# Load order, small tables, idle-clock products, zero-point clear, attention end and turns of a two-layer cross-attention and feed-forward kernel

## The diff under test

- Loads: x, then the first wq piece in two halves, the second piece, the context, and so on. The six small tables (norm weights, three index tables, zero points, scales) become two, issued behind the first ring pieces. ScalarE and VectorE follow that order, and ScalarE loads its exponential table at once.
- Idle-clock products: 12 instead of 10 at the start, and 2 or 3 at each wait up to the first key/value product.
- Zero-point clear: one memset of `zs` after slot 0 becomes four, in slots 2 to 5; that of `onehot` goes to slot 1.
- Attention end: the probabilities of unit 6 are scaled by VectorE instead of GpSimd, those of unit 7 are turned in two halves into two banks and copied and multiplied by halves, both last outputs are copied by ScalarE instead of VectorE, and one weight conversion of ScalarE moves one slot later.
- Channel attention: score tiles 0 and 2 are no longer scaled; their turn is a product with a diagonal of the reciprocal sums (ScalarE makes it). Tile 7 is scaled by ScalarE, the other five by GpSimd, none by VectorE. Turns and copies have a new order, with fewer idle-clock products.

```diff
         def sp_first(sp):
+            half = slice(0, PW // 2)
             sp.dma_start(xacc[:, :], x_in).then_inc(s_x, 16)
+            sp.dma_start(piece_raw("q0", 0)[:, half], piece_dram("q0", 0)[:, half]).then_inc(s_raw_first, 16)
+            half = slice(PW // 2, PW)
+            sp.dma_start(piece_raw("q0", 0)[:, half], piece_dram("q0", 0)[:, half]).then_inc(s_raw[0], 16)
+            sp_piece(sp, 1)
             sp.dma_start(xn[:, :].rearrange("p (k b t) -> p k b t", k=KT, b=NB), ctxT_in).then_inc(s_ctxT, 16)
-            for n in range(3):
+            for n in range(2, 4):
                 sp_piece(sp, n)
-            sp.dma_start(normw[:, 0:2], norm_in).then_inc(s_norm, 16)
-            sp_piece(sp, 3)
-            sp.wait_ge(s_const, 4)
...
+            sp.dma_start(row_table[:, :], row_table_in).then_inc(s_idx_in, 16)
             for n in range(4, RING):
                 sp_piece(sp, n)
+            sp.dma_start(z_table[0:z_rows, :], z_table_in).then_inc(s_z_in, 16)
...
         def pe_latents(pe):
             pe.wait_ge(s_const, 3)
-            pe_keep_clock(pe, b_tp, 10)
+            pe_keep_clock(pe, b_tp, 12)
...
             if j == 0:
+                pe_keep_clock(pe, b_tp, 3)
                 pe.wait_ge(s_xlo, 1)
+                pe_keep_clock(pe, b_tp, 2)
...
-                if kt % 2 == 0:
+                if j == 0 and kt == 0:
+                    pe.wait_ge(s_lo_first, 1)
+                elif j == 0 and kt == 1:
+                    pe.wait_ge(s_lo["q0"], 1)
+                elif kt % 2 == 0:
+                    if j == 0:
+                        pe_keep_clock(pe, b_tp, 2)
+                        pe.wait_ge(s_hi["q1"], 1)
+                        pe_keep_clock(pe, b_tp, 3)
                     pe.wait_ge(s_lo[f"q{kt // 2}"], j + 1)
...
         def pe_key_value(pe, j):
             if j == 0:
+                pe_keep_clock(pe, b_tp, 2)
+                pe.wait_ge(s_hi["kv"], 1)
+                pe_keep_clock(pe, b_tp, 2)
                 pe.wait_ge(s_clo, 1)
...
+        def pe_turn_probs_last(pe, b):
+
+            to = (b_tp, b_kv)[b]
...
+            pe.wait_ge(s_pn, UNITS + b)
+            for n in range(2):
+                mm = pe.transpose(to[:, n * P:(n + 1) * P], prob[:, 2 * b + n, :], ident[:, :])
+            mm.then_inc(s_tp, 1)
+
+        def pe_values_last(pe):
+            pe.wait_ge(s_ao, UNITS - 1)
+            for b in range(NB):
+                pe.wait_ge(s_pT, UNITS + b)
+                mm = pe.matmul(b_pv[:, b * 256:(b + 1) * 256], vv[:, (UNITS - 1) % 3, b, :], pT[:, b, :], start=True, stop=True)
+            mm.then_inc(s_pv, 1)
...
+            pe_turn_probs(pe, last - 1)
             pe_output(pe, last - 2, (0,))
-            pe_turn_probs(pe, last - 1)
-            pe_output(pe, last - 2, (1,))
             pe_turn_keys(pe, last)
             pe_values(pe, last - 1)
             pe_scores(pe, last)
-            pe_output(pe, last - 2, (2, 3))
-            pe_output(pe, last - 1, (0, 1))
-            pe_turn_probs(pe, last)
-            pe_output(pe, last - 1, (2,))
-            pe_values(pe, last)
-            pe_output(pe, last - 1, (3,))
+            pe_output(pe, last - 2, (1, 2, 3))
+            pe_turn_probs_last(pe, 0)
+            pe_output(pe, last - 1, (0,))
+            pe_turn_probs_last(pe, 1)
+            pe_output(pe, last - 1, (1,))
+            pe_values_last(pe)
+            pe_output(pe, last - 1, (2, 3))
             pe_output(pe, last)
...
             for k in range(4):
                 m, n = 2 * half + k // 2, 2 * pair + k % 2
-                mm = pe.transpose(b_t1[u % 3][:, k * P:(k + 1) * P], pr[:, b, n, m * P:(m + 1) * P], ident[:, :])
+                to, frm = turn_bank(u)[:, k * P:(k + 1) * P], pr[:, b, n, m * P:(m + 1) * P]
+                if scaled:
+                    mm = pe.matmul(to, frm, diag[:, n, :], start=True, stop=True)
+                else:
+                    mm = pe.transpose(to, frm, ident[:, :])
...
+        def act_channel_diagonal(act, t):
+            act.wait_ge(s_r1, t + 1)
+            act.activation(diag[:, t // 2, :], ident[:, :], ACT.Copy, scale=rc1[:, t:t + 1]).then_inc(s_diag, 1)
+
+        def act_channel_norm(act, t):
+            act.wait_ge(s_r1, t + 1)
+            act.activation(pr[:, t % 2, t // 2, :], pr[:, t % 2, t // 2, :], ACT.Copy, scale=rc1[:, t:t + 1]).then_inc(s_n1_act, 1)
...
+        def norm_before_last(dve, u):
+
+            dve.wait_ge(s_rec, u + 1)
+            dve.tensor_tensor(prob[:, :, :], prob[:, :, :], rsum[:, :].unsqueeze(2).to_broadcast([P, 4, P]),
+                              ALU.mult).then_inc(s_pn, 1)
...
-            if j >= UNITS:
-                copy_outputs(dve, j - 2)
...
             dve_channel_max(dve, 5)
-            channel_norm(dve, 3)
             dve_channel_reciprocal(dve, 4)
             dve_channel_max(dve, 6)
+            dve_channel_copy(dve, 1)
             dve_channel_reciprocal(dve, 5)
             dve_channel_max(dve, 7)
             dve_channel_reciprocal(dve, 6)
-            dve_channel_copy(dve, 1)
+            dve_channel_copy(dve, 3)
             dve_channel_reciprocal(dve, 7)
-            channel_norm(dve, 7)
-            dve_channel_copy(dve, 3)
...
-        def pool_clear_zero_points(pool):
-            pool.memset(zs[0:ZROWS, :].bitcast(F32), 0.0).then_inc(s_const, 1)
-            pool.memset(onehot[:, :, :].bitcast(F32), 0.0).then_inc(s_const, 1)
+        def pool_clear_zero_points(pool, n):
+            w = ZCOLS // 4
+            pool.memset(zs[0:ZROWS, n * w:(n + 1) * w].bitcast(F32), 0.0).then_inc(s_zero, 1)
```

More of the change, by code:

```diff
@@ L71 @@
 EARLY_GU = 6
-NORM_ON_DVE = (3, 7)
+SCALED_IN_TURN = (0, 2)
+NORM_ON_ACT = 7
+TURN_ORDER = (0, 2, 1, 3, 4, 5, 6, 7)
 LORA_CUTS = 4
@@ L150, in build_program @@
         ngrp = at(116576, "ngrp", [P, 2, P], F32R)
-        idx_raw, idx_f = at(118112, "idx_raw", [P, 20], I32), at(118208, "idx_f", [P, 20])
+        row_table = at(119040, "row_table", [P, 26], I32)
+        idx_raw, norm_raw = row_table[:, 0:20], row_table[:, 24:26].bitcast(F32)
+        idx_f = at(118208, "idx_f", [P, 20])
         idx_n, idx = at(118304, "idx_n", [P, 20]), at(118400, "idx", [P, 20], I32)
@@ L160, in build_program @@
         onehot_dn = at(130784, "onehot_dn", [P, 12, ZROWS], F32R)
-        z_raw = at(130784, "z_raw", [P, 16], I32)
-        z_val = at(130848, "z_val", [P, 16, PACK], I32)
-        z_scl = at(131360, "z_scl", [P, 16 * PACK])
+        z_table = at(130784, "z_table", [P, 16 + 16 * PACK], I32)
+        z_raw, z_scl = z_table[:, 0:16], z_table[:, 16:16 + 16 * PACK].bitcast(F32)
+        z_val = at(131360, "z_val", [P, 16, PACK], I32)
         z_part = at(131872, "z_part", [P, 2, 16 * PACK], F32R)
@@ L197, in build_program @@
         stat3 = at(204576, "stat3", [P, 2, 6])
-        s_const = sem("s_const")
-        s_x, s_ctxT, s_norm, s_small_in = sem("s_x"), sem("s_ctxT"), sem("s_norm"), sem("s_small_in")
+        diag = at(204640, "diag", [P, 2, P])
+        s_const, s_table, s_zero = sem("s_const"), sem("s_table"), sem("s_zero")
+        s_x, s_ctxT = sem("s_x"), sem("s_ctxT")
         s_raw = sems("s_raw", RING)
+        s_raw_first, s_hi_first, s_lo_first = sem("s_raw_first"), sem("s_hi_first"), sem("s_lo_first")
         s_bn, s_rstd, s_xn, s_xc, s_byr = (sem(f"s_{n}") for n in ("bn", "rstd", "xn", "xc", "byr"))
@@ L221, in build_program @@
         s_qShi, s_qSlo, s_vT = sem("s_qShi"), sem("s_qSlo"), sem("s_vT")
-        s_s1, s_m1, s_e1, s_r1, s_n1_dve, s_n1_pool, s_t1, s_p1_act, s_p1_dve, s_v1 = (
-            sem(f"s_{n}") for n in ("s1", "m1", "e1", "r1", "n1_dve", "n1_pool", "t1", "p1_act", "p1_dve", "v1"))
+        s_s1, s_m1, s_e1, s_r1, s_diag, s_n1_act, s_n1_pool, s_t1, s_p1_act, s_p1_dve, s_v1 = (
+            sem(f"s_{n}") for n in ("s1", "m1", "e1", "r1", "diag", "n1_act", "n1_pool", "t1", "p1_act", "p1_dve", "v1"))
         s_tx4, s_x3, s_x4f, s_x4hi, s_x4lo, s_y, s_ysc, s_sc, s_route, s_rexp, s_h, s_hval, s_th4, s_hshi, s_hslo, s_lhi, s_llo, s_o4, s_y4, s_out = (
@@ L425, in sp_zero_points @@
             sp.wait_ge(s_zout, 32)
-            sp.wait_ge(s_const, 5)
+            sp.wait_ge(s_zero, 4)
             for n, part in enumerate((HI, HI, LO)):
@@ L545, in pe_turn_probs @@
             for n in range(4):
-                if n == 2 and j == UNITS - 1:
-                    pe.wait_ge(s_pn, j + 2)
                 mm = pe.transpose(b_tp[:, n * P:(n + 1) * P], prob[:, n, :], ident[:, :])
             mm.then_inc(s_tp, 1)
+        def pe_turn_probs_last(pe, b):
+            to = (b_tp, b_kv)[b]
+            if b == 1:
+                pe.wait_ge(s_kn, UNITS)
+                pe.wait_ge(s_v, UNITS)
+            pe.wait_ge(s_pn, UNITS + b)
[8 more added lines that the diff above has]
+            mm.then_inc(s_pv, 1)
         def pe_values(pe, j):
@@ L734, in turned, with turn_bank @@
             eng.wait_ge((s_p1_act, s_p1_dve)[u % 2], u // 2 + 1)
+        def turn_bank(u):
```

(124 more changed lines are left out.)

23 lines of the change are left out of this document (4 added, 19 removed).

## The computation

```python
# x, ctx: (16, 64, 512); each core has two batches of each
# 1. attention: 32 query heads, 8 key/value heads of 128, keys from context and latents
q, k, v = LN(x) @ Wq, concat(ctx, LN(x)) @ Wk, concat(ctx, LN(x)) @ Wv
p = softmax(RMS(q) @ RMS(k).T / sqrt(128))
x = x + (p @ v) @ Wo                        # Wo: 4096 x 512
# 2. gated feed-forward, 512 -> 1376 -> 512; weights are 4-bit, W = scale[g] * (w4 - (zero[g] + 1))
x = x + (silu(LN(x) @ Wg) * (LN(x) @ Wu)) @ Wd
# 3. channel attention: per batch, 512 x 512 scores over 64 positions
a = softmax(einsum('bcn,bcm->bnm', ctx, LN(x)) / 8)
x = x + einsum('bnm,bcm->bcn', a, ctx)
# 4. base product plus routed low-rank experts (8 of rank 64)
x = x + LN(x) @ W_org.T + sum_e coeff[e] * (LN(x) @ down[e]) @ up[e]
```

## The kernel as it stood

| | |
|---|---|
| time, median of 3 runs (range) | 194.04 us (191.87 to 205.23) |
| the profiled execution: its time / span of its slowest core | 192.43 us / 190.9 us |
| spans of the eight cores | 186.5 to 190.9 us |
| mean granted TensorE clock, slowest core / all cores | 0.982 / 0.982 to 1.000 |
| busy, share of the span: PE, VectorE, ScalarE, GpSimd | 90%, 69%, 54%, 45% |
| chain that ended last: PE, VectorE, DMA, issue, GpSimd, ScalarE | 38%, 17%, 14%, 14%, 8%, 5% |

### One profiled run, no edit

How to read it: one execution, slowest core, us unless ns; L and a number is a source line. 1 busy time by engine, 2 the same in 40 slices (tenths; PEclk the granted TensorE clock), 3 DMA queues, 4 the chain that set the end, 5 groups by cost and what they waited for, 6 DMA issues and landing times.

```text
span 190.9 us, 3517 instructions; the slowest of 8 cores (186.5 to 190.9 us)
## 1 busy us (share of the span) xinstructions
PE 171.3 (90%) x963; PEld 133.8 (70%) x963; DVE 132.1 (69%) x209; ACT 103.4 (54%) x276; POOL 85.5 (45%) x102
## 2 busy tenths in 40 slices
PE   5729997999989999899999998998899999889994
PEld 5528885947938869579586553786698886656893
DVE  1276558199879689797783788799999537845432
ACT  0374865964966876948747235134445844822310
POOL 2100692745370374532338870487015239898100
PEclk9966999999999999999999999999999999999999
DMA  5899998665998958959978961574106600000001
GB/s 135 255 314 323 314 283 265 205 239 174 234 375 228 287 219 264 354 161 266 380 259 236 347 235 55 124 253 121 43 0 208 287 2 3 2 0 2 3 0 55
DMA packets 11349, 35.84 MB, mean 188 GB/s; under 512 B 2186, under 2 KB 3164, under 8 KB 10946
## 3 DMA queue, kind: packets, MB, share of 16 engines
q1 hardware_dynamic: 9218, 27.16, 44.1%
q0 software_dynamic: 2112, 8.46, 14.1%
HBM read 35.22 MB, written 0.39 MB: 187 GB/s over the span
## 4 chain that ended last, share of the span: by engine, by line
PE 38%; DVE 17%; DMA 14%; issue 14%; POOL 8%; ACT 5%; SPq 1%; DVEq 1%; POOLq 0%; ACTq 0%
DMA ring<-wo 10%; PE bank L501 6%; PE bank L670 5%; DMA ring<-wq 4%; PE bank L565 4%; PE bank L467 4%; PE bank L514 3%; DVE gu_early L351 2%; DVE wkv L277 2%; PE bank L631 2%; POOL gu_raw L319 2%; PE bank L727 2%; PE bank L810 2%; POOL rms L1437 2%; PE bank L761 2%
## 5 line engine op out<-in xcount | busy, mean ns | idle before, releaser
L565 PE MATMUL bank<-ring,aoT 128*128 128x512 f32 x64 | 30.0, 598 | 2.4 <-DMA ring<-wo 1.0
L501 PE MATMUL bank<-wq,kvT 128*128 128x512 f32 x96 | 26.0, 424 | 4.5 <-DVE kvT L1065 4.5
L514 PE MATMUL bank<-wkv,kvT 128*128 128x256 f32 x192 | 25.3, 288 | 0.4 <-DVE wkv L277 0.4
L501 PEld LDWEIGHTS bank<-wq,kvT 128*128 128x128 f32 x96 | 19.0, 205 | 9.2 <-issue 5.3
L514 PEld LDWEIGHTS bank<-wkv,kvT 128*128 128x128 f32 x192 | 23.9, 190 | 1.0 <-issue 0.6
L277 DVE TENSOR_TENSOR wq<-ring,wq 128x1024 fp32r<-128x1024 f32 x16 | 19.5, 1218 | 6.3 <-ACT wq L273 6.3
L565 PEld LDWEIGHTS bank<-ring,aoT 128*128 128x128 f32 x64 | 11.2, 190 | 14.2 <-issue 14.1
L273 ACT ACTIVATE wq<-ring 128x1024 fp32r<-128x1024 f32 x16 | 16.9, 1066 | 4.2 <-DMA ring<-wq 4.2
L467 PE MATMUL bank<-ident 128*128 128x128 f32 x92 | 15.5, 317 | 2.5 <-POOL idx_raw L1403 1.9
L319 POOL DMA_INDIRECT dn_raw<-down_s,idx x12 | 16.1, 1338 | 3.4 <-issue 3.4
L467 PEld LDWEIGHTS bank<-ident 128*128 128x128 f32 x92 | 13.4, 221 | 5.1 <-issue 5.1
(11 more groups left out here) (170 smaller groups left out, 357.1 us busy)
## 6 DMA issues: line engine op xcount, KB each, us to landing
ring<-wq SPq DMA_DIRECT2D x16, 512.0 KB, 9.5
ring<-wo SPq DMA_DIRECT2D x16, 512.0 KB, 8.9
ring<-wkv SPq DMA_DIRECT2D x8, 512.0 KB, 8.2
lora_raw<-ldown SPq DMA_DIRECT2D x1, 1024.0 KB
lora_raw<-worgT SPq DMA_DIRECT2D x1, 1024.0 KB, 6.9
lora_raw<-lup SPq DMA_DIRECT2D x1, 1024.0 KB, 8.9
packed<-gu_q SPq DMA_DIRECT2D x2, 344.0 KB, 9.4
xacc<-x SPq DMA_DIRECT2D x1, 256.0 KB, 2.7
```

What stands on the lines that cost most here:

```text
L501: mm = pe.matmul(query_bank(j)[:, :], kvT[:, l, kt, 1:3, :], wq[:, j % 2, r, kt, :], start=(kt == 0 and n == 0), stop=(kt == KT - 1 and n ...
L514: mm = pe.matmul(b_kv[:, b * 256:(b + 1) * 256], kvT[:, l, kt, 2 * b:2 * b + 2, :], wkv[:, r, kt, :], start=(kt == 0 and n == 0), stop=(kt ...
L565: mm = pe.matmul(b_res[:, :], aoT[j % 2][:, h, :, :], piece_raw(kind, j)[:, (h % 2) * D:(h % 2 + 1) * D], start=False, stop=(j == UNITS - ...
```

## Timing with the edit

Change in run time: -1.5%.

| | before | after |
|---|---|---|
| time, median (range) | 191.87 us (190.42 to 205.23, 5 runs) | 189.15 us (188.38 to 203.14, 5 runs) |
| the profiled execution: time / span of its slowest core | 192.43 / 190.9 us | 188.92 / 187.4 us |
| spans of the eight cores in it | 186.5 to 190.9 us | 184.2 to 187.4 us |

The ratio is 0.9854, with a 95% interval of 0.9807 to 0.9900: 1.5% faster, where 4 to 5% was forecast.

A forecast was written before the change was run, and what follows sets the result against it. The prediction took TensorE, busy 90% of the span, to set the pace. Gains of 3.5 + 2 + 1.8 + 1.5 = 8.8 us, some lost, meant 8 off the profiled 192.4: 184.5 us forecast, range 180 to 189.

The forecast's parts named there:

- The start, 3.5 us kept: First query product: begins near 9.5 us, not 12.93, ends near 13.5, not 18.0; 3.5 us kept after the key/value product's wait.
- About 2 us of it clock: In the start: of the 3.5 us kept, about 2 come from the low granted clock seen in those slices.
- The zero-point clear: GpSimd's clear and the step behind it, ahead of unit 1's root mean square: cut in four later slots, frees about 2 us.
- a second taker: DMA engines, 90% busy or more for several slices after 9.5 us: later pieces need not come earlier, so some gain is lost.
- Attention end, 1.5 to 2 us: After the last product of probabilities and values: overlapping halves and earlier probabilities scaled on VectorE give 1.5 to 2 us.
- Channel attention, 1.5 us: VectorE's last-row scaling delays a turned copy that TensorE awaits; scaled turns and the new order give about 1.5 us.

## Review

### Why the prediction was wrong

The forecast was 184.5 us (180 to 189) from 8.8 us of gains, less a little; the change took the time to 189.15 us, 1.5% off (ratio 0.9854). **The main cause: 5.5 of the 8.8 us were to come from the start (loads and idle-clock products 3.5, zero-point clear 2), and they were read from one core that was late by itself. On a core that is not late the start gives nothing: with the new start alone (loads, tables, idle-clock products, zero-point clear) the mean span of cores at full clock was 187.6 us, as before, and the shortest 186.3 instead of 186.1. It repairs the late cores only, and that took 1.2 us off the slowest core (189.9 to 188.7, medians). The new attention end and channel attention alone took 1.4 us off the slowest core (to 188.5) and 2.1 us off the mean at full clock (187.6 to 185.5).** Both together took 2.4 us off the slowest core.

What makes a core the slowest apart from the clock is in part the loads. In the profiles of three kernels, the one with the new start alone, the one with the two new ends alone and the one with the idle-clock products alone, the three longest spans of the eight belong to the three cores whose TensorE waited 0.9 to 2.5 us for output weights.

- *The start, 3.5 us kept: wrong, and this is the step that failed first.* It was read from the page's core, which had the lowest clock of the eight. There the first key/value product does begin 3.4 us earlier, at 14.43 instead of 17.86 us, but a gain on one late core is a gain in time only down to the next slowest core. On core 3 of the same execution, at full clock, the first key/value product began at 14.53 us; after the change it begins at 14.55 us on a core at full clock. The query product does begin 1.8 us earlier, as forecast near 9.5 us, but the next product waits for its own weights, which come no earlier. ScalarE converts them (core 3 before, core 0 after):

```profile
11.74 1.06 ACT L273 ACTIVATE wkv<-ring 128x1024 fp32r<-128x1024 f32 x1
```

```profile
11.99 1.06 ACT L276 ACTIVATE wkv<-ring 128x1024 fp32r<-128x1024 f32 x1 [0.90 <-DMA ring<-wkv]
```

 The DMA engines are full there: from 9.5 to 14.3 us they are 0.95 to 1.03 busy and move 292 to 328 GB/s on every core, before and after. So a new order of the loads can trade who comes first, not bring all of them earlier. The Trainium skill, HBM Reference, section Specifications, gives a core about 358 GB/s as its share when both cores of a memory domain stream; the traces agree in the start, where no core of either kernel goes above 341 GB/s in stretches of about 5 us from 9.5 to 24 us; later, the page before has single slices of 4.8 us of up to 380 GB/s.
- *About 2 us of it clock: right as a mechanism, small as a gain.* Before, 5.7 of 8 cores had a lower mean clock, after none. On the slowest core the first query product took 5.09 us, with a mean clock of 0.62 from 9.5 to 14.3 us, and now takes two times 1.62. But idle-clock products alone (products without a use, which fill TensorE's waits), with the old loads, gave a ratio of 0.9973 (0.9931 to 1.0015), the same as the whole start: the slowest core's median span fell from 189.9 to 189.2 us. With them the median core of the profile leads that of the kernel before by 1.0 us where the second key/value product ends (24.9 and 25.9 us) and by 0.5 us at the end of the attention (116.3 and 116.8 us). Half of what the clock gives is lost on the way; what takes it stays open.
- *The zero-point clear, cut in four so that GpSimd comes earlier to the root mean square, 2 us: there, then gone.* Unit 2's query product ended 1.3 us earlier on a core at full clock, unit 3's at 44.0 us as before. GpSimd took it: the squares for unit 2's root mean square were ready by about 30.2 us, yet its power began at 33.27 us, behind unit 0's probabilities, a gather (1.07 us) and the clear of the one-hot buffer (0.43 us) that the change moved there. With gather and clear ahead of the probabilities, in GpSimd's idle time, it began at 31.65 us and unit 3's query product ended 1.0 us earlier in the median. The Trainium skill, PSUM — Partial Sum Buffer, section Engine vs sequencer instructions, calls GpSimd's queue a strict FIFO; the trace agrees, since an operation with its input ready stood more than 2 us behind others.
- *What was kept had a second taker, which the forecast named but priced at less than 1 us.* With gather and clear moved ahead, TensorE waited 1.1 to 2.4 us for output weights on four of six cores, where with the change as it is it waits 0.6 to 1.8 us on five of eight. The cores became 1.5 us shorter in the mean (185.9 to 184.4 us), but the ratio, 0.9884 from two runs, did not improve; in one of the two, 3.4 us of the time lie outside the slowest core's span, and why is not known. With half of the output weights left out on top, the attention ended 1.6 us earlier in the median than in the changed kernel, and the slowest core's span fell from 187.5 to 185.9 us.
- *Attention end, 1.5 to 2 us: right, the size too large.* Measured 1.1 us between unit 7's queries and the end of the attention, on cores at full clock. TensorE now goes on into the last output products without a break: its waits from 92 to 116 us were 1.9 us before and are 1.2 us after. The other 0.4 us show in no wait.
- *Channel attention, 1.5 us: right.* The stretch from the end of the feed-forward to the last value product fell from 21.0 to 19.4 us; 0.4 us of it went ahead of the next layer norm, so 1.2 us stay.

So the sum over the ends was 3.3 us by forecast and 1.7 to 2.3 by measurement on cores at full clock (1.7 is the mean span with the whole change, 185.9 us, against 187.6 with the new start alone). The sum over the start was 5.5 us by forecast; measured, it is none on a core at full clock and 1.2 us on the slowest core.

### What to carry to other kernels

On several cores, compare the marks of each stage on a core that shows the full clock before taking a term from the slowest core's page: what only a late core gains shortens the time down to the next slowest core and no further, and the lead of a single product counts only where the next product's own inputs come earlier too. Follow a lead through at least two more slots; an in-order engine off the path (here GpSimd) with a gather and a clear in its queue can return it without being busy. Where the DMA engines stand at 95% or more, an earlier consumer can turn into a wait for loads, and the cores with such waits were among the slowest here.

### What the runs showed of the hardware

- A wait of TensorE in the middle can cost the clock as well, and its length alone does not decide it. With the gather issued later, core 4 waited 2.53 us ahead of 50.10 us, and from 50 to 54 us its granted clock was 0.57; core 2 of the same execution waited 2.67 us ahead of 50.80 us and stayed at 1.00. In the start of the kernel before, core 5 waited 3.39 us and then took 3.00 us for the query product, core 2 waited 2.81 us and took 4.58 us.
- The last store of 128 KB, the same on all cores, ended 2.1 us after VectorE's last instruction on five cores after the change and 3.0 to 3.4 us on the others (cores 3, 4 and 7, of which core 7 is the slowest); in the profile before it took 2.1 to 2.3 us on all eight. With 2.1 us there, core 7 would have taken 186.1 us. What makes it longer stays open.
- The time is 1.5 to 1.6 us above the slowest core's span in every compared run of the kernels before and after, but 2.2 us in the median run of the kernel with the new start alone, 2.1 to 2.6 us in four of ten runs with the idle-clock products alone, and 3.4 us in one of two runs with gather and clear moved ahead; no row shows why.
